# Clipping the up half of the mixture's odd pairs with two Relus on ScalarE, and a semaphore for each weight part of the first expert

**Profiler page.** How to read it: one execution, slowest core, us unless ns; L and a number is a source line. 1 busy time by engine, 2 the same in 40 slices (tenths; PEclk the granted TensorE clock), 3 DMA queues, 4 the chain that set the end, 5 groups by cost and what they waited for, 6 DMA issues and landing times. The chain is left out here.

```text
span 1078.6 us, 17199 instructions; the slowest of 8 cores (1074.5 to 1078.6 us)
## 1 busy us (share of the span) xinstructions
PE 947.0 (88%) x5806; PEld 412.1 (38%) x5806; DVE 781.6 (72%) x1381; ACT 684.5 (63%) x1181; POOL 552.6 (51%) x618
## 2 busy tenths in 40 slices
PE   5979899899989999899899999898978669999947
PEld 2434333333433334333333344343433226656523
DVE  4696678888878888888778644666438858888656
ACT  5856466666666666666666766455545349999924
POOL 4988433433443335334343446455544328888834
PEclk9999999999989999999999999999989969999969
DMA  9500100010000000000000000000000000000000
GB/s 242 133 1 1 30 1 1 2 30 1 1 10 22 1 1 23 8 1 2 1 1 2 1 1 1 1 1 1 1 0 1 1 1 2 2 2 2 2 1 10
DMA packets 20006, 14.57 MB, mean 14 GB/s; under 512 B 5040, under 2 KB 17232, under 8 KB 19920
## 3 DMA queue, kind: packets, MB, share of 16 engines
q1 hardware_dynamic: 19920, 13.48, 4.8%
HBM read 10.06 MB, written 0.26 MB: 10 GB/s over the span
## 5 line engine op out<-in xcount | busy, mean ns | idle before, releaser
L741 POOL TENSOR_TENSOR HL<-H,HH 128x512 f16<-128x512 f32 x256 | 301.4, 1179 | 379.2 <-ACT HH L711 376.8
L711 ACT CAST HH<-H 128x512 f16<-128x512 f32 x256 | 156.7, 612 | 14.4 <-DVE H L807 14.2
L1604 DVE TENSOR_REDUCE MX<-PS 128x2 f32<-128x1024 f32 x128 | 155.7, 1217 | 13.6 <-PE PS L1586 13.6
L704 ACT ACTIVATE SG<-PS 128x512 f32<-128x512 f32 x150 | 89.5, 597 | 110.0 <-PE PS L350 109.4
L1597 ACT ACTIVATE P<-PS 128x1024 f32<-128x1024 f32 x128 | 131.3, 1026 | 40.4 <-PE PS L1580 39.6
L799 DVE SCALAR_TENSOR_TENSOR SG<-SG,PS 128x512 f32<-128x512 f32 x150 | 102.7, 685 | 66.8 <-ACT SG L704 65.3
L807 DVE SCALAR_TENSOR_TENSOR H<-SG,PS 128x512 f32<-128x512 f32 x106 | 72.4, 683 | 99.1 <-PE PS L350 72.9
L1417 POOL TENSOR_TENSOR PL<-P,PH 128x512 f16<-128x512 f32 x109 | 125.4, 1174 | 30.9 <-ACT PH L1395 28.9
L701 ACT ACTIVATE SG<-PS 128x512 f32<-128x512 f32 x106 | 63.1, 595 | 81.8 <-PE PS L350 81.3
L811 DVE TENSOR_TENSOR H<-SG,PS 128x512 f32<-128x512 f32 x150 | 103.0, 687 | 5.2
L348 PE MATMUL PS<-XTH,WG 128*128 128x512 f16 x256 | 98.7, 386 | 9.1 <-issue 3.9
(11 more groups left out here) (255 smaller groups left out, 1850.2 us busy)
## 6 DMA issues: line engine op xcount, KB each, us to landing
WST<-in_L_ffn_Wg SPq DMA_DIRECT2D x8, 256.0 KB, 5.5
WST<-in_L_ffn_Wu SPq DMA_DIRECT2D x8, 256.0 KB, 5.5
WST<-in_L_ffn_Wd SPq DMA_DIRECT2D x8, 256.0 KB, 6.8
KR<-KQ SPq DMA_DIRECT2D x48, 32.0 KB, 1.9
QA<-KQ SPq DMA_DIRECT2D x48, 32.0 KB, 1.9
X<-in_L_attn_x SPq DMA_DIRECT2D x4, 256.0 KB, 7.1
RMD<-in_L_ffn_down_proj SPq DMA_DIRECT2D x1, 512.0 KB, 8.9
RWQ<-in_L_attn_Wq SPq DMA_DIRECT2D x1, 256.0 KB, 3.8
```

The costliest lines, as they stand in the source:

```text
L704: nc.scalar.activation(SG[:, n % 2, :], PS[:, ffn_bank(n, 0), :], ACT.Tanh, scale=0.5)\
L711: nc.scalar.copy(HH[:, m % 4, :], H32[:, m % 4, :]).then_inc(s["hi"], 1)
L741: nc.gpsimd.tensor_tensor(HL[:, m % 4, :], H32[:, m % 4, :], HH[:, m % 4, :], ALU.subtract).then_inc(s["h"], 1)
L1604: nc.vector.reduce_max(MX0[:, u % 2, i, 2 * pair:2 * pair + 2], PS[:, M0_BANK:M0_BANK + 2, :], AX.X)\
```

**Old kernel.**

- median of 3 runs: 1080.79 us
- profiled execution, its own time: 1080.57 us
- its span (slowest core; 1074.5 to 1078.6 over the cores): 1078.6 us
- TensorE busy: 947.0 us (88%)
- VectorE busy: 781.6 us (72%)
- ScalarE busy: 684.5 us (63%)
- GpSimd busy: 552.6 us (51%)

**Computes.**

```python
x = x + 0.5 * L0_ffn(layernorm(x))       # 8 experts, all applied: silu(x@Wg) * (x@Wu) @ Wd, summed
x = x + L0_attn(layernorm(x))            # 16 heads of 8, on every fourth token
x = x + 0.5 * L0_ffn(layernorm(x))
x = x + 0.5 * L1_ffn(layernorm(x))       # the mixture
x = x + L1_attn(layernorm(x))            # 8 heads of 64, one key/value head
x = x + 0.5 * L1_ffn(layernorm(x))       # the mixture again

def L1_ffn(x):                           # 16 experts of width 64, top 2; LIMIT 7, ALPHA 1.702
    logits = x @ router_weight
    topk_w, topk_i = top_k(logits, 2); scores = softmax(topk_w) at topk_i, else 0
    gu = einsum('th,ehf->tef', x, gate_up_proj) + gate_up_proj_bias
    gate, up = gu[..., ::2], gu[..., 1::2]
    gate = minimum(gate, LIMIT)
    up = clip(up, -LIMIT, LIMIT)
    act = (up + 1.0) * gate * sigmoid(gate * ALPHA)
    return einsum('tei,eih,te->th', act, down_proj, scores) + scores @ down_proj_bias
```

**Modification.** For odd pairs the clip leaves VectorE. ScalarE computes UR = Relu(LIMIT - BU - up) and then UC = Relu(2 LIMIT - UR), which is the clipped value plus LIMIT; the operation that makes MH adds 1 - LIMIT where it took a maximum before. For the start, expert 0's three parts get a semaphore each and expert 1's third part one apart from the other two; the gate waits for the low half of Wg alone, up for that of Wu, down for that of Wd, and VectorE makes the low half of Wg before it applies the norm. A few increments that nobody needed are gone.

```diff
+        ld_e0 = [sem(f"ld_e0_{a}") for a in range(3)]
+        ld_e1, ld_e1d = sem("ld_e1"), sem("ld_e1d")
+        ld_e = [ld_e0, [ld_e1, ld_e1, ld_e1d], *[[sem(f"ld_e{e}")] * 3 for e in range(2, E0)]]
...
+                nc.vector.tensor_scalar(BUR[:, :], BU[:, :], -1.0, LIMIT, ALU.mult, ALU.add).then_inc(c["derived"], 1)
+                nc.vector.memset(TOP[:, :], 2.0 * LIMIT).then_inc(c["derived"], 1)
...
             if n == lag:
-                return [(1, 0), (1, 1), (1, 2)]
+                return [(1, 0), (1, 1)]
+            if n == lag + 1:
+                return [(1, 2)]
...
         def expert_hi(a_, e, a):
-            a_.wait_ge(ld_e[e], 48)
+            a_.wait_ge(ld_e[e][a], 16 * sum(part is ld_e[e][a] for part in ld_e[e]))
...
                         if half == 0 and n < FSTEPS and f == 0:
+                            pe.wait_ge(c["elo"], 2 * e + 1)
+                        if half == 1 and n < FSTEPS and f == 0:
                             pe.wait_ge(c["elo"], 2 * e + 2)
-                            pe.wait_ge(c["elod"], e + 1)
...
                     pe.wait_ge(s["h"], m + 1)
+                    if m < FSTEPS and f == 0:
+                        pe.wait_ge(c["elod"], e + 1)
...
             norm_stats(v, 0, 0)
+            expert_lo(v, nc.vector, 0, 0)
             norm_apply(v, 0, 0)
-            for part in range(2):
-                expert_lo(v, nc.vector, 0, part)
+            expert_lo(v, nc.vector, 0, 1)
             norm_lo(v, 0, 0, C_BANK)
...
+        def up_by_act(m):
+            return m % 2 == 1
+
+        def up_wait(eng, s, m, kept):
+            if up_by_act(m):
+                eng.wait_ge(s["ur2" if kept else "ur1"], (m + 1) // 2)
+            else:
+                eng.wait_ge(s["uc"], m // 2 + 1)
...
                 if r:
-                    pe.wait_ge(s["uc"], moe_last(r))
+                    up_wait(pe, s, moe_last(r) - 1, False)
...
         def moe_act(a, s, r, half, span, kv):
             k = r % PAIRS
             if half == 0:
+                m = r - 1
+                if moe_live(m, span) and up_by_act(m):
+                    a.wait_ge(s["up"], m + 1)
+                    if m > 1:
+                        a.wait_ge(s["ur2"], m // 2)
+                    nc.scalar.activation(UR[:, :], PS[:, moe_bank(m, MU_BANK), :], ACT.Relu,
+                                         bias=BUR[:, m % PAIRS:m % PAIRS + 1], scale=-1.0).then_inc(s["ur1"], 1)
+                    a.wait_ge(s["ur1"], (m + 1) // 2)
+                    if m >= 4:
+                        a.wait_ge(s["prod"], m - 3)
+                    nc.scalar.activation(UC[:, m % 4, :], UR[:, :], ACT.Relu, bias=TOP[:, 0:1], scale=-1.0)\
+                        .then_inc(s["ur2"], 1)
                 m = r - HI_LAG
...
                 m = r - 1
-                if moe_live(m, span):
+                if moe_live(m, span) and not up_by_act(m):
...
+                if up_by_act(m):
+                    up_wait(v, s, m, True)
                 nc.vector.scalar_tensor_tensor(out=MH32[:, m % 2, :], in0=UC[:, m % 4, :], scalar=1.0 - LIMIT,
-                                               in1=PS[:, moe_bank(m, MB_BANK), :], op0=ALU.max, op1=ALU.mult)\
+                                               in1=PS[:, moe_bank(m, MB_BANK), :],
+                                               op0=ALU.add if up_by_act(m) else ALU.max, op1=ALU.mult)\
```

More of the change, by code:

```diff
@@ L99, in program @@
         BU1 = sb("BU1", [P, PAIRS])
+        BUR = sb("BUR", [P, PAIRS])
+        TOP = sb("TOP", [P, 1])
         BGA = sb("BGA", [P, PAIRS])
@@ L189, in program @@
         YTM = sb("YTM", [P, GT], F32, moe)
+        UR = sb("UR", [P, GT], F32, moe)
         moe.close()
@@ L216, in program @@
         ld_x = [sem(f"ld_x{g}") for g in range(NG)]
-        ld_e = [sem(f"ld_e{e}") for e in range(E0)]
+        ld_e0 = [sem(f"ld_e0_{a}") for a in range(3)]
+        ld_e1, ld_e1d = sem("ld_e1"), sem("ld_e1d")
+        ld_e = [ld_e0, [ld_e1, ld_e1, ld_e1d], *[[sem(f"ld_e{e}")] * 3 for e in range(2, E0)]]
         ld_w = sem("ld_w")
         ld_c = sem("ld_c")
-        c = sems("const", "zero idn iota whi wlo ehi elo elod pad pool one derived vzero vone kq s16")
+        c = sems("const", "zero idn whi wlo ehi elo elod pad pool one derived vzero kq")
         out_done = sem("out_done")
@@ L408, in constants_dve @@
                 nc.vector.memset(MT1[:, :, :], 0.0)
-                nc.vector.memset(S16[:, :, :], 0.0).then_inc(c["s16"], 1)
+                nc.vector.memset(S16[:, :, :], 0.0)
             if n == PIECES_AT:
@@ L417, in constants_dve @@
             if n == PIECES_AT + len(pieces) - 1:
-                v.wait_ge(c["derived"], 3)
+                v.wait_ge(c["derived"], 5)
             if 0 <= n - PIECES_AT - 1 < len(pieces):
@@ L446, in constants_pool @@
                 for half in range(2):
-                    g_.memset(V0[:, half, :, :, D0:D0 + 1], 1.0).then_inc(c["vone"], 1)
+                    g_.memset(V0[:, half, :, :, D0:D0 + 1], 1.0).then_inc(c["vzero"], 1)
             if n == 8:
@@ L457, in constants_pool @@
                 for e in (2 * (n - 20), 2 * (n - 20) + 1):
-                    g_.memset(IOTA[:, e:e + 1], float(e)).then_inc(c["iota"], 1)
+                    g_.memset(IOTA[:, e:e + 1], float(e))
         U0 = NG * (H0 // HPU)
@@ L1541, in att0_project_dve @@
             v.wait_ge(s["kqv"], 3 * g + 3)
-            v.wait_ge(c["vone"], 2)
+            v.wait_ge(c["vzero"], 2 * TG + 2)
             if g >= 2:
@@ L1717, in program @@
         ffn_s = sems("ffn", "gate up tanh silu prod hi h down yt ft x")
-        moe_s = sems("moe", "gate up uc silu gb b prod hi h down yt ft x lg lgs t8 dl i8 ifl th w12 sa sc "
+        moe_s = sems("moe", "gate up uc ur1 ur2 silu gb b prod hi h down yt ft x lg lgs t8 dl i8 ifl th w12 sa sc "
                             "s16h s16 st s2")
@@ L1733, in expert @@
                 w = WST[:, e % 4, :, :]
-                sp.dma_start(w[:, 0, :], d["L0_ffn_Wg"][e]).then_inc(ld_e[e], 16)
-                sp.dma_start(w[:, 1, :], d["L0_ffn_Wu"][e]).then_inc(ld_e[e], 16)
+                sp.dma_start(w[:, 0, :], d["L0_ffn_Wg"][e]).then_inc(ld_e[e][0], 16)
+                sp.dma_start(w[:, 1, :], d["L0_ffn_Wu"][e]).then_inc(ld_e[e][1], 16)
                 sp.dma_start(w[:, 2, :].rearrange("p (f c) -> p f c", c=C),
-                             d["L0_ffn_Wd"][e].rearrange("(f p) c -> p f c", p=P)).then_inc(ld_e[e], 16)
+                             d["L0_ffn_Wd"][e].rearrange("(f p) c -> p f c", p=P)).then_inc(ld_e[e][2], 16)
             for g in range(NG):
```

**Estimate beforehand.** The prediction took TensorE (88% busy) to bound the kernel. From 1080.8 us it subtracted 1.3 us for the start and 4.1 us for the mixed stretch, counting zero for the last mixture: 1075.4 us, range 1069 to 1082.

**Outcome.** The kernel needs nearly the same time, 0.32% less.

The changed kernel took 1078.45 us (median of 13 runs) against 1081.93 us before in the same comparison: ratio 0.9968, 95% interval 0.9954 to 0.9983, so 3.5 us faster, a change well under 2%. Its profiled execution took 1076.68 us.

A forecast was written before the change was run, and what follows sets the result against it.

The forecast's parts named there:

- the one of 2.6 us: Mixed stretch: the longest of TensorE's 16 waits for UC on VectorE, expected to stay.
- The mixed term: Mixed stretch: half of TensorE's waits for UC, (10.8 - 2.6) us without the longest, goes: 4.1 us gained.
- a cast's 0.62 us: Odd pairs: each of two operations put on ScalarE takes about 0.62 us; VectorE loses one of 0.74 us.
- The start term: Start: casts and first gate matmul come earlier, 0.95 us and some tenths more; 1.3 us gained and kept.
- I count zero: Last mixture, no FFN beside it: 1.2 us extra ScalarE work before the MHH cast meets 0.74 us saved on VectorE.
- way to slower: Stretches without FFN work: Relus delay MHH and MHL, 4.8 us lost; if the 4.1 us also fail, 1084.3 us.

**Why the forecast held, and where its terms were off.**

The change had two parts. It gave the first expert's weight parts their own semaphores, and it moved the clip of the mixture's odd pairs from one VectorE operation to two Relus on ScalarE. The forecast was 1075.4 us, 5.4 us under the kernel before; measured were 1078.45 against 1081.93 us, 3.5 us faster, inside the range of 1069 to 1082. The sign and the place of the gain were right, but the sum was 1.9 us too large. The mean span of one core is the finer measure here (over dies on which no core's clock was under 0.955): 1076.86 us before and 1073.83 us after, timed in separate comparisons, so 3.0 us.

**Main cause of the gain: in the mixed steps, TensorE no longer waits for the clip of odd pairs.** Of 16 waits for UC (10.8 us) 8 are left (8.0 us), and the one of 2.6 us stays as forecast. With the start alone changed a core took 1075.59 us; with the Relus in the mixed steps added to that, and nowhere else, 1071.53 us: 4.1 us less.

**The mixed term, forecast as 4.1 us, half of the waits but the longest.** At equal clock it was 3.7 us: the stretch took 128.8 us with the clip on VectorE and 125.1 with the Relus where no low-clock spell fell into it, 130.4 and 126.8 where one did. In the profiled pair all eight cores had the spell before and none after, which shows 5.3 us; another profile of the same kernel had it again on five cores. So 1.6 of the 5.3 us are no lasting part of the change, and 1.1 of them are lost again in the stretch behind: on the three cores that missed the spell with the clip on VectorE, that stretch took 47.7 us instead of 46.6.

The forecast took the waits as the rows show them and gave odd pairs half of 8.2 us. Rows show only 2.8 us gone (10.8 to 8.0). But a wait costs more than its row shows, since the records of matmuls overlap: an odd step's up matmul stood 0.59 us behind the one before it, with 0.20 us of wait in its row, and now stands 0.23 us behind. Counted from start to start, what the up matmuls of the mixed stretch lost over 0.22 us each fell from 13.4 to 9.8 us (one core with the start alone changed, one with the full change, both without the spell), which is 3.6 of the 3.7 us. So the mechanism is as forecast, and that the size fits is partly luck: too large a share of waits that were read too short. ScalarE did get to the clip early: its Relu began 0.09 us ahead of the step's first MG matmul (677.16 and 677.25), VectorE's clip in the next step 0.21 us behind it (681.32 and 681.11). The Relus were priced at a cast's 0.62 us and took 0.69 and 0.72 us.

**The start term, forecast as 1.3 us.** With the start alone changed, a core's span fell by 1.3 us (1076.86 to 1075.59). The steps to it were off on both sides: the first gate moved by 2.0 us, from 12.35 to 10.35, and not by 1.3, and not all of it was kept. The low half placed ahead of the norm gave nothing back, since VectorE still waited 0.94 us behind it for RSf, which GpSimd makes for the norm.

**The step that failed: "I count zero" for the mixture without FFN work.** The delay of the cast to MHH (the high half of MH, from which GpSimd makes the low half MHL, which the down matmul needs) was seen, and taken as made good by the 0.74 us saved on VectorE; the four-group stretch without FFN steps got no term at all. With the Relus in these stretches only, the one without FFN steps took 47.4 us against 46.6, and the MH operations of the last mixture 13.1 us from first to last against 12.6. That is 1.3 us. In the profile of the full change the two stages were 2.4 us longer in all (47.85 for 46.6, 23.9 for 22.75), but most of the first difference isn't the Relus': on five of six cores whose mixed stretch had no low-clock spell it was 47.7 us without them. Mean core spans put the step higher: the Relus everywhere instead of in the mixed steps only cost 2.3 us (1073.83 against 1071.53, timed separately), and the Relus in the late stretches on top of the changed start 2.8 us (1078.41 from only 8 cores, against 1075.59), or 2.4 us less what the kernel before differed between those two chips. That would be the whole gap between 5.4 us and the 3.0 us of a core; a microsecond of it has no stage to its name. The forecast's way to slower had the same step at 4.8 us, by 8 odd pairs; there are 10. In the last mixture it is the order on ScalarE: with the cast ahead of the Relus the 13.1 us became 12.2. A faster VectorE couldn't pay for it, because the chain runs through MH, the cast, GpSimd's 1.15 us and the down matmul, and the 1.4 us of Relus stand in that chain: the down matmul that waited 0.94 us for MHL now waited 1.54 us. Without FFN steps the same swap made things worse (48.4 us), so there the reason is open beyond one added wait of 0.87 us for MHL.

**What lies between the terms and the time.** The Relus alone, with the old start, brought 0.8 us a core, where 4.1 less 2.3 us would be 1.8; that difference of 1.0 us is open too. The mean granted clock of every changed kernel was lower (0.9654 with the full change and 0.9660 with the Relus alone, 0.9690 before), and low-clock spells fell into the part ahead of the mixture, which the Relus don't touch. Granted clock from 300 to 310 us on cores 0 and 2 of the kernel before, then on core 1 after:

```profile
300.00:310.00 10.00, 8.87 (x52) 3.78 (x53) 7.18 (x10) 8.87 (x19) 3.58 (x4) 1.00 0.01 2
...
300.00:310.00 10.00, 8.71 (x36) 3.42 (x35) 5.98 (x8) 7.48 (x15) 3.25 (x4) 0.66 0.01 2
```

```profile
300.00:310.00 10.00, 9.60 (x42) 4.16 (x43) 4.81 (x7) 6.76 (x14) 2.31 (x2) 0.70 0.01 2
```

The FFN group around it took 103.5 us on core 0 and 106.2 on the two others. Such a spell, there or near 205 us, showed on 3 of 8 cores before, on all 8 in one profile of the full change and on 3 of 8 in the other, and on at least 3 in every other profile. The slowest of eight cores sets the time, so it probably hits nearly always. Why the changed kernels have more of them on average wasn't isolated. A further 0.3 us (92.4 for 92.1 us in the second FFN group, in every changed kernel) belongs to something that all of them share; the two added operations for BUR and TOP are candidates, which no run isolated.

Two sentences of the Trainium skill bear on this. Its page "ScalarE: Activation LUTs", section "Table sets: the hidden batching unit", says that relu is in every table set as filler; the trace agrees, with six table loads before and six after, so Relu between Silus cost none. The same page, "Rules for kernel authors", advises VectorE and not ScalarE for relu, max and min, as up to about 3 times faster per element in bf16; here, for float32 from PSUM, one Relu took 0.69 us and VectorE's two-operation clip 0.74, so one operation costs about the same on either engine, and ScalarE pays more only because a clip on both sides needs two of them.

**What to carry to other kernels.**

Moving an operation to an idle engine pays where the engine that had it was what the others waited for, and costs where the new engine is itself a link of the last chain: decide it by stage, not for the whole kernel. Here the Relus in the mixed steps alone were 2.3 us a core better than the Relus everywhere, 1071.53 against 1073.83 us (timed in separate comparisons). When a move is meant to be free, look up what stands behind it in the new engine's order, and price that. And price a wait of TensorE from the start of one matmul to the start of the next: here a row's 0.20 us of wait was 0.37 us of lost time.

**What the runs showed of the hardware.**

A core's time moves in steps. Stages of the same work came out as 125.1, 126.8 or 128.3 us, 101.5 or 103.2, and 103.5, 105.1 or 106.2 us, according to whether a spell at the lower clock level fell into them, and this differed from core to core of one execution and between executions of one kernel. A spell can also move rather than go: with the start alone changed, the three cores that had none in the mixed stretch took 1.1 us longer in the next. A gain of 2 us can be hidden or doubled by that in a single profile; comparing the mixed stretch between cores of equal granted clock gave it to 0.1 us (128.8 to 125.1, 130.4 to 126.8).
